# Attention on one core: four of 64 maxima tiles a unit go through ScalarE and GpSimd, and TensorE's key steps get a new order

### Which function is being tuned?

```python
# x: (4, 2048, 256); attention with 16 heads of 16
xn = layernorm(x)
q, k = rope(xn @ Wq.T), rope(xn @ Wk.T)
attn = softmax(q @ k.T / sqrt(16))        # (4, 16, 2048, 2048)
x = x + (attn @ v) @ w_out.T + b_out + feed_forward_1(xn)
xn = layernorm(x)
x = x + gated_scan_attention(xn) + feed_forward_2(xn)
```

### What does the change do?

The first M tile of every sixteen (key tiles 0, 4, 8 and 12 of a unit, `c` = 0) is no longer reduced by VectorE. ScalarE copies it from PSUM to SBUF, and GpSimd folds its 512 columns to 64 in three halvings; a halving takes the difference, clamps it at zero from below, and adds it back, which is a maximum. VectorE reduces the four folded tiles of a unit in one instruction, at the next unit's tile 0, and the steps that turn the maxima into rows move from tile 0 to tile 1. TensorE's order within a pair of key steps becomes the list `ORDER`: bursts of 384, 384 and 256 columns of the 1024, where they were of 340, 342 and 342, with other places among the S and M. GpSimd's copy of v moves to the middle of the odd unit before. TensorE waits for the row maxima at a unit's first S and no longer at its first M.

```diff
+        COPIED, STRIDE, N_COPIED = 0, 16, 4
+        FIRST_FOLDS = 2
+        ORDER = (("S", 0), ("M", 0), ("W", 384), ("M", 1), ("S", 1), ("M", 2), ("S", 2), ("S", 3), ("M", 3),
+                 ("W", 384), ("S", 4), ("M", 4), ("M", 5), ("S", 5), ("S", 6), ("M", 6), ("W", 256), ("S", 7),
+                 ("M", 7))
...
+        def copy_index(tile, c):
+            return (4 * tile + c - COPIED) // STRIDE
+
+        def is_copied(g_off, tile, c):
+
+            inside = (4 * tile + c - COPIED) % STRIDE == 0 and 0 <= copy_index(tile, c) < N_COPIED
+            return inside and (g_off > 1 or (g_off == 1 and tile >= AHEAD))
+
+        def fold_count(turn, g_off, i):
+
+            return turn * (PERIOD * N_COPIED) + (N_COPIED * (g_off - 2) + i + 1 + FIRST_FOLDS)
...
-            def burst(turn, j, kt, third):
-
-                if third == 0:
-                    weigh(turn, j, kt, 0, 340)
-                elif third == 1:
-                    weigh(turn, j, kt, 340, 512)
-                    weigh(turn, j, kt + 1, 0, 170)
-                else:
-                    weigh(turn, j, kt + 1, 170, 512)
+            def burst(turn, j, kt, q0, q1):
+
+                for i in range(2):
+                    a, b = max(q0 - 512 * i, 0), min(q1 - 512 * i, 512)
+                    if a < b:
+                        weigh(turn, j, kt + i, a, b)
...
-                pe.wait_ge(neg_loaded[j % 3], (turn * (PERIOD // 3) + (j // 3 + 1)) * (2 * 16))
                 for kt in range(0, KT, 2):
-                    for slot in range(8):
-                        u, tile = max_tile(j, kt + slot // 4)
-                        more = exists(turn, u)
-                        if more and slot % 2 == 0:
-                            max_scores(turn, u, tile, slot % 4)
-                        scores(turn, j, kt + slot // 4, slot % 4)
-                        if more and slot % 2 == 1:
-                            max_scores(turn, u, tile, slot % 4)
-                        if slot in (2, 5, 7):
-                            third = (2, 5, 7).index(slot)
-                            if kt > 0:
-                                burst(turn, j, kt - 2, third)
-                            elif j > 0:
-                                burst(turn, j - 1, KT - 2, third)
+                    weighed = 0
                     if is_last(turn, j) and kt == 8:
                         first_projection()
-
-            pe.wait_ge(ones_set, 3)
-            pe.wait_ge(ones_set_too, 1)
+                    for kind, n in ORDER:
+                        step = kt + n // 4
+                        if kind == "M":
+                            u, tile = max_tile(j, step)
+                            if exists(turn, u):
+                                max_scores(turn, u, tile, n % 4)
+                        elif kind == "S":
+                            if step == 0 and n == 0:
+                                pe.wait_ge(neg_loaded[j % 3], (turn * (PERIOD // 3) + (j // 3 + 1)) * (2 * 16))
+                            scores(turn, j, step, n % 4)
+                        else:
+                            if kt > 0:
+                                burst(turn, j, kt - 2, weighed, weighed + n)
+                            elif j > 0:
+                                burst(turn, j - 1, KT - 2, weighed, weighed + n)
+                            weighed += n
...
+            def copy_scores(turn, u, tile, c):
+
+                n = max_number(u, tile, c)
+                i = copy_index(tile, c)
+                if u > 2 or (u == 2 and i >= N_COPIED - FIRST_FOLDS):
+                    act.wait_ge(mx_folded, fold_count(turn, u - 1, i))
+                act.wait_ge(mx_full[n % NMX], max_count(turn, n) + 1)
+                copy(mx_copy[i][:, :], psum[:, NST + n % NMX, :]).then_inc(mx_free[n % NMX], 1)
...
-                for kt in range(KT):
+                for kt in range(0, KT, 2):
                     if kt == 2 and j > 0:
                         copy_output(turn, j - 1)
                     if is_last(turn, j) and kt in (6, 8):
                         attention_hi(0, (kt - 6) // 2)
                     if is_last(turn, j) and kt == 14:
                         residual_normal(0, 0)
-                    for c in range(4):
-                        exponentials(turn, j, kt, c)
+                    for kind, n in ORDER:
+                        step = kt + n // 4
+                        if kind == "S":
+                            exponentials(turn, j, step, n % 4)
+                        elif kind == "M":
+                            u, tile = max_tile(j, step)
+                            if exists(turn, u) and is_copied(u, tile, n % 4):
+                                copy_scores(turn, u, tile, n % 4)
...
+            def folded_maxima(turn, g_off):
+
+                i0 = N_COPIED - FIRST_FOLDS if g_off == 1 else 0
+                dve.wait_ge(mx_folded, fold_count(turn, g_off, N_COPIED - 1))
+                tile, c, every = COPIED // 4, COPIED % 4, STRIDE // 8
+                row, chunk = KT // 2 * max_head(c) + tile // 2, max_chunk(tile, c)
+                rows = slice(row + every * i0, row + every * (N_COPIED - 1) + 1, every)
+                v.tensor_reduce(max_part[g_off % 3][:, rows, chunk], mx_fold[g_off % 2][:, i0:N_COPIED, :],
+                                AX.X, ALU.max).then_inc(folds_read, 1)
...
-                    maxima(turn, g_off, tile, c)
-                    if tile == 0 and g_off > 0:
+                    if not is_copied(g_off, tile, c):
+                        maxima(turn, g_off, tile, c)
+                    if tile == 0 and c == 3 and g_off > 1:
+                        folded_maxima(turn, g_off - 1)
+                    if tile == 1 and g_off > 0:
...
+            def fold(dst, src, width):
+
+                g_.tensor_tensor(mx_half[:, 0:width], src[:, 0:width], src[:, width:2 * width], ALU.subtract)
+                pool.drain()
+                g_.tensor_scalar(mx_half[:, 0:width], mx_half[:, 0:width], FLOAT_MAX, 0.0, ALU.min, ALU.max)
+                pool.drain()
+                last = g_.tensor_tensor(dst, mx_half[:, 0:width], src[:, width:2 * width], ALU.add)
+                pool.drain()
+                return last
+
+            def fold_scores(turn, u, tile, c):
+
+                n, i = max_number(u, tile, c), copy_index(tile, c)
+                src = mx_copy[i]
+                pool.wait_ge(mx_free[n % NMX], max_count(turn, n) + (1 + OPEN))
+                fold(src[:, 0:256], src, 256)
+                fold(src[:, 0:128], src, 128)
+                if u > 2:
+                    pool.wait_ge(folds_read, turn * PERIOD + (u - 2))
+                fold(mx_fold[u % 2][:, i, :], src, FOLD).then_inc(mx_folded, 1)
+
```

More of the change, by code:

```diff
@@ L34 @@
 RSQRT_SEED = 0x5F3759DF
+FLOAT_MAX = 3.4028234663852886e38
 OPEN, OPEN_DMA = 1, 16
@@ L112, in build @@
         neg_t = [sb(f"neg_t{j}", [P, 32]) for j in range(NOUT)]
+        FOLD = 64
+        mx_copy = [sb(f"mx_copy{i}", [P, 512]) for i in range(4)]
+        mx_half = sb("mx_half", [P, 256])
+        mx_fold = [sb(f"mx_fold{i}", [P, 4, FOLD]) for i in range(2)]
         below_last = words[first] + words[attn]
@@ L200, in build @@
         mx_full, mx_free = sems("mx_full", NMX), sems("mx_free", NMX)
+        mx_folded, folds_read = sem("mx_folded"), sem("folds_read")
         pv_done = sems("pv_done", NP)
@@ L771, in unit @@
             def unit(turn, j):
-                pe.wait_ge(neg_loaded[j % 3], (turn * (PERIOD // 3) + (j // 3 + 1)) * (2 * 16))
                 for kt in range(0, KT, 2):
-                    for slot in range(8):
-                        u, tile = max_tile(j, kt + slot // 4)
-                        more = exists(turn, u)
-                        if more and slot % 2 == 0:
-                            max_scores(turn, u, tile, slot % 4)
-                        scores(turn, j, kt + slot // 4, slot % 4)
-                        if more and slot % 2 == 1:
-                            max_scores(turn, u, tile, slot % 4)
-                        if slot in (2, 5, 7):
-                            third = (2, 5, 7).index(slot)
-                            if kt > 0:
-                                burst(turn, j, kt - 2, third)
-                            elif j > 0:
-                                burst(turn, j - 1, KT - 2, third)
+                    weighed = 0
                     if is_last(turn, j) and kt == 8:
                         first_projection()
-            pe.wait_ge(ones_set, 3)
-            pe.wait_ge(ones_set_too, 1)
+                    for kind, n in ORDER:
[14 more added lines that the diff above has]
+                            weighed += n
             run_units(pe, unit)
             xn_transposes2(Banks(pe, ring3, "head", 0), 0, 0)
-            for third in range(3):
-                burst(LOOP, 3, KT - 2, third)
+            burst(LOOP, 3, KT - 2, 0, 1024)
             end_phase(pe, 2)
@@ L1161, in shift_rows @@
```

(19 more changed lines are left out.)

### What did one profiled run look like?

The page is one execution under the profiler, slowest core; times in us unless marked ns, Lnnn a source line. Parts: engine busy times, 40 slices in busy tenths (PEclk is TensorE's granted clock), DMA queues, the critical chain, the costliest instruction groups (busy, mean ns, idle before and its releaser), DMA issues.

```text
span 3567.2 us, 81840 instructions
## 1 busy us (share of the span) xinstructions
PE 3432.6 (96%) x29136; PEld 1792.5 (50%) x29136; DVE 3284.9 (92%) x6290; ACT 2626.5 (74%) x4874; POOL 676.7 (19%) x383
## 2 busy tenths in 40 slices
PE   7999799999999999999999999999999998999996
PEld 5666444444444444444444444444444445878785
DVE  8999699999999999999999999999999974778785
ACT  2333258888888888888888888888888885555653
POOL 6889500000000000000000000000000002455554
PEclk9999779999999999999999999999999999999998
DMA  4444601121111122111111211111121120112110
GB/s 144 135 135 123 148 3 24 31 34 24 24 24 24 24 33 33 24 23 25 23 24 30 36 23 24 25 24 24 31 35 24 24 63 29 53 55 72 49 60 24
DMA packets 92139, 159.12 MB, mean 45 GB/s; under 512 B 18624, under 2 KB 54944, under 8 KB 85344
## 3 DMA queue, kind: packets, MB, share of 16 engines
q1 hardware_dynamic: 91744, 153.86, 19.5%
HBM read 93.01 MB, written 60.82 MB: 43 GB/s over the span
## 4 chain that ended last, share of the span: by engine, by line
PE 73%; issue 7%; POOL 6%; DVE 4%; ACT 3%; POOLq 3%; DVEq 2%; DMA 1%; SPq 0%; ACTq 0%
PE psum L718 31%; PE psum L696 21%; PE psum L705 19%; POOLq L1378 3%; POOL parts L1383 1%; POOL r_cos L1379 1%; POOL r_sin L1377 1%; PE psum L633 1%; POOL x_in L1387 1%; DVE psum L1273 1%; DVE stats L1214 1%; ACT xn L944 1%; ACT z L944 1%; DVEq L1212 1%; DVEq L1306 1%
## 5 line engine op out<-in xcount | busy, mean ns | idle before, releaser
L1151 DVE TENSOR_REDUCE max_part<-psum 128x1 f32<-128x512 f32 x4096 | 2469.3, 679 | 26.8 <-PE psum L696 26.8
L923 ACT ACTIVATE probs<-psum 128x512 f32<-128x512 f32 x4096 | 2154.2, 597 | 329.4 <-PE psum L705 325.4
L696 PE MATMUL psum<-k_stk,q_stk 48*128 48x512 f32 x4096 | 1494.3, 456 | 33.4 <-DMA k_stk<-scratch_k 21.7
L705 PE MATMUL psum<-q_stk,k_stk 50*128 50x512 f32 x4096 | 1461.0, 451 | 2.3 <-ACT probs L923 2.3
L718 PE MATMUL psum<-probs,v_head 128*32 128x340 f32 (+3 forms) x16384 | 1209.6, 390 | 0.1
L696 PEld LDWEIGHTS psum<-k_stk,q_stk 48*128 48x128 f32 x4096 | 659.9, 187 | 566.3 <-issue 415.5
L705 PEld LDWEIGHTS psum<-q_stk,k_stk 50*128 50x128 f32 x4096 | 651.3, 185 | 436.5 <-ACT probs L923 388.1
L718 PEld LDWEIGHTS psum<-probs,v_head 128*32 128x32 f32 x16384 | 376.8, 108 | 463.9 <-issue 441.6
L1417 POOL COPY v_head<-v_all 128x512 f32 (+1 forms) x32 | 19.7, 616 | 2340.1 <-ACT o_head L851 2340.1
L851 ACT ACTIVATE parts<-r_cos 128x512 fp32r<-128x512 f32 x64 | 40.1, 626 | 248.2 <-POOL r_cos L1379 248.2
L1005 ACT ACTIVATE q<-psum,col 128x512 f32<-128x512 f32 x64 | 44.2, 690 | 134.5 <-PE psum L633 134.5
(11 more groups left out here) (153 smaller groups left out, 3308.8 us busy)
## 6 DMA issues: line engine op xcount, KB each, us to landing
q_stk<-scratch_q SPq DMA_DIRECT2D x192, 128.0 KB, 4.3
k_stk<-scratch_k SPq DMA_DIRECT2D x192, 128.0 KB, 7.7
scratch_q<-parts SPq DMA_DIRECT2D x32, 512.0 KB, 3.6
scratch_k<-parts SPq DMA_DIRECT2D x32, 512.0 KB, 4.1
scratch_o<-o_head SPq DMA_DIRECT2D x256, 34.0 KB
x_in<-in_x SPq DMA_DIRECT2D x16, 512.0 KB, 3.9
scratch_x<-x_in SPq DMA_DIRECT2D x16, 512.0 KB, 2.9
a_raw<-scratch_o SPq DMA_DIRECT2D x32, 256.0 KB
```

What stands on the lines that cost most here:

```text
L696: mm(psum[:, NST + n % NMX, :], q_stk[buffer(u)][rows, q0:q0 + P].bitcast(F32R), k_stk[buffer(u)][rows, k0:k0 + 512].bitcast(F32R), start= ...
L705: mm(psum[:, n % NST, :], k_stk[buffer(j)][rows, kt * P:(kt + 1) * P].bitcast(F32R), q_stk[buffer(j)][rows, q0:q0 + 512].bitcast(F32R), st ...
L923: nc.scalar.activation(probs[kt % NP][:, c * 512:(c + 1) * 512], psum[:, n % NST, :], ACT.Exp, scale=HD ** -0.5).then_inc(st_free[n % NST], 1)
L1151: v.tensor_reduce(max_part[g_off % 3][:, row, chunk:chunk + 1], psum[:, NST + n % NMX, :], AX.X, ALU.max)\
```

### How fast was the old version?

| what | value |
|---|---|
| median of 3 runs | 3568.89 us (3564.14 to 3577.78) |
| the profiled execution's own time | 3569.04 us |
| its span | 3567.2 us |
| TensorE matmul busy | 3432.6 us, 96% |
| VectorE busy | 3284.9 us, 92% |
| ScalarE busy | 2626.5 us, 74% |
| GpSimd busy | 676.7 us, 19% |
| maxima, VectorE, 4096 of them | 2469.3 us busy |
| exponentials, ScalarE, 4096 of them | 2154.2 us busy |

### What was predicted before the run?

VectorE was taken to set the pace at 38.9 us a unit; with three engines within 2%, 4.70 us a pair made 37.6 us a unit, 1.3 us less for some 60 units, 75 us: 3495 us, range 3450 to 3575 us.

### What happened to the run time?

New time over old: 1.0099, so slower.

The kernel after takes 3606.14 us (3603.57 to 3610.62, 4 runs) against 3571.35 us (3564.14 to 3577.78, 4 runs) for the one before: a ratio of 1.0099, 95% interval 1.0075 to 1.0123, so about 35 us more. (The ratios in this document are estimated from all runs of a comparison, with their interval, and are not exactly the quotient of the two medians.) The profiled execution has a span of 3606.7 us against 3567.2 us.

A forecast was written before the change was run, and what follows sets the result against it.

The forecast's parts named there:

- The term that was put at nothing: Between units: the sum gave TensorE no wait for ScalarE's output copy, which counted only as 0.6 us of ScalarE's work.
- eight steady pairs of 4.70 us: Key-step pairs of a unit: 4.70 us each, 37.6 us a unit, 1.3 us less for some 60 steady units, 75 us.
- VectorE sets the pace: VectorE's maxima: 38.9 us a unit, loses 2.4 us of reductions, gains one of 0.3 us, could run at 36.8 us.
- If the last section of a pair, 1.78 us, were as quick as the second, 1.63 us, a pair would take 4.63 us.: TensorE between weighing bursts: both sections hold six key matmuls; at equal speed a pair takes 4.63 us, a unit 37.0 us.
- nearly full as well: ScalarE's work in a unit: 64 exponentials of 0.526, 0.6 for the output, 4 copies of about 0.53: 36.4 us.
- Same-head neighbours, my rival to the slower side: TensorE, two places a pair: 0.07 us allowed; rival 0.2 us each, kernel about 3650 us; slower by over 0.5%: chance 0.15.
- GpSimd off the path: GpSimd's folds of the copied tiles: off the path, four tiles early, so no time was put down for them.
- VectorE's extra reduction: VectorE, one reduction of 128x256 from SBUF a unit: estimated at 0.3 us, between 0.20 and 0.60 us of other sizes.

### Why was the prediction wrong?

I had forecast 3495 us, 74 us less than the kernel before; the measured change is about 35 us more.

**What made the kernel slower.** The attention goes through 64 units, each of eight pairs of key steps. Between the last weighing of a unit and the first of the next, which write one PSUM bank, ScalarE must copy the output out of it (0.60 us). TensorE's new order puts one more score matmul behind the last weighing, and the copy stands behind that matmul's exponential in ScalarE's list, and behind others still in hand: it begins 0.96 us after the bank is full, where it began 0.13 us after (0.47 us with that one exponential behind the copy). This is the larger part. TensorE also has four matmuls of scores and maxima to do meanwhile, 0.66 us, where it had six, 0.90 us. It waits for the copy 1.0 us, 30 times in 30 units, and the pair of key steps rises from 4.84 to 5.75 us. The others gain 0.37 us a unit together, which leaves 0.54 us x 64 = 35 us, the measured loss. It was isolated in both directions: the new order put alone into the kernel before took 3614.65 us with the same wait, and the kernel after with the output copied one tile's exponential earlier took 3579.39 us, and with the first weighing two matmuls later as well 3569.92 us, level with before.

**The term that was put at nothing.** My sum was eight steady pairs of 4.70 us, 37.6 us a unit; the single place a unit where TensorE depends on ScalarE's copy was left out. Measured were 39.2 us. Of the 1.6 us between, 1.05 stand in the pair with the output copy (5.75 against 4.70) and 0.52 in three later pairs (5.01, 4.81 and 4.80), at least the first of which VectorE stretches as it turns the row maxima; the other four were at 4.71. The old order passed the output copy with nothing to spare (the next weighing began 0.14 us behind the copy's end, the median of 31 units, and the matmuls in between filled the time), and the profile of before showed it only as ten short waits of weight loads, 2.8 us in 1200.

**"VectorE sets the pace", 38.9 us a unit down to 36.8 possible.** It was busy 1190.9 of 1200 us, and the reading was right as far as it went, but not what follows from it. (The 38.9 us also hold the pauses of TensorE every twelve units; without them a unit took 38.7 us, and its steady pairs 4.78 us, so 4.70 us was a gain of 0.08 us on such a pair and not of 0.16.) With its reductions cut short in four tiles a unit and nothing else changed, the kernel took 3539.43 us, 29 us less; every pair but the one with the output copy stopped at 4.78 us. The Trainium skill, "Perfetto Trace Analysis", section "Optimizing Scalar/DVE Operations", says that with VectorE saturated a move of some work to ScalarE or even GpSimd may make sense; here 29 us was all that relief of VectorE by itself gave in the old order.

**"If the last section of a pair, 1.78 us, were as quick as the second, 1.63 us, a pair would take 4.63 us."** A section runs from one weighing burst to the next. This reason failed too. The section of 1.78 us stayed at 1.78 us with VectorE relieved, and TensorE's weight loads for the scores then waited 212.9 of 1200 us for exponentials and not at all for maxima. I read this as the loop of TensorE and ScalarE through three score banks; no run changed the number of banks. The old order's floor is thus about 4.78 us a pair, 38.2 us a unit, 1% below the 38.7 us that the kernel before took.

**ScalarE "nearly full as well", 36.4 us.** The sum of its work was right and led astray. With copies, folds and the old order the kernel took 3652.94 us: a copy added about 0.40 us to its pair though ScalarE was idle 0.5 to 0.6 us of that pair, because the idle lies where it waits for TensorE and not where the copy is. The kernel after does take the copies at no visible cost (4.71 us with a copy and without), and there ScalarE copies behind the pair's first exponential and not ahead of it. With the copy ahead of it in nearly the same order of TensorE, pairs with a copy took 4.90 us and those without 4.62 to 4.64 us. So the copy's place in ScalarE's list seems to count at least as much as TensorE's order; no run moved it by itself. On top of the new order, copies and folds brought 3614.65 to 3606.14 us, some 8 us, and the intervals of the two overlap.

**Same-head neighbours, my rival to the slower side.** Two matmuls that use the same rows of the array stand behind each other in two places a pair; I had allowed 0.07 us a pair for them, and 0.4 us at the worst. The forecast of a possible loss named the wrong mechanism: with the heads alternating the kernel took 3612.16 us, the unit 39.24 us against 39.21, and the wait for the output copy stayed. The price itself stays open, as the pairs without a copy got 0.07 to 0.09 us shorter in that run. That a steady pair came out at 4.71 us against my 4.70 was chance: the three sections in the new order are 1.72, 1.23 and 1.76 us, with the bursts of 384 columns at 0.79 to 0.85 us where 340 took 0.71, and none of them is what I had added up.

**GpSimd off the path** was right, and so was the small size of VectorE's extra reduction, 0.41 us where I had estimated 0.3. Its folds of one tile end some 5.2 us after they begin and it is idle 4 to 5 us until the next; VectorE never waits for it in the 1200 us, and its reductions from PSUM take 681 ns against 676.

### What carries over to other kernels?

A saturated engine shows one limit. Before its relief is priced, cut its work on the chip with nothing moved elsewhere; if the pace stops at once, a loop of two other engines through few buffers stands right behind it. When bursts are moved within a steady order, look at the seam between units too: count what lies between the last writer of a bank, its copy out, and the next writer, and where that copy stands in its engine's list. A place that shows no wait can still have nothing to spare. Idle time of an engine can only take new work if the work is ready in the gap; otherwise it comes on top.

### What did the runs show that I had not expected?

**GpSimd in the way of one small VectorE operation.** From the groups of the kernel after, 1000 to 2200 us:

```profile
L1214 DVE TENSOR_TENSOR neg_hl<-neg_max,neg_hl 128x16 fp32r<-128x16 f32 x30 | 5.8, 192 | 0.0
```

This subtraction of two SBUF tiles took 160 ns in the kernel before and 192 ns now. The mean hides two cases: six of the 30 took 0.30 us, and the other 24 took 0.16 to 0.17. Each of the six began about 0.05 us behind a fold's subtraction on GpSimd, as the one at 1534.37 us behind that of 1534.32 to 1534.64. Of the 24, 22 began ahead of the fold's subtraction that they overlapped, and two 0.03 us behind it. The Trainium skill, "SBUF — State Buffer", section "Who interferes with whom", says that a VectorE instruction with two SBUF inputs contends with a GpSimd instruction that reads SBUF, and that VectorE's reductions never do. The trace agrees with it in the six; an overlap alone did not lengthen the others. The reductions from PSUM beside the same folds took 681 ns against 676. The cost is 0.03 us a unit, nothing here.

**The turns of the loop.** Twelve units make a turn, and between turns TensorE pauses. The chain of the kernel after, and then that of the one before, at the same turn:

```profile
1458.38 3.19 issue
1461.57 0.79 PE psum L728
...
1462.52 1.44 PE psum L741 x8
```

```profile
1448.01 2.35 issue
1450.36 0.49 PE psum L696
...
1451.51 0.71 PE psum L718 x8
```

The pause was longer, and behind it a burst of 384 columns took 1.44 us where others took 0.85. The granted clock was 0.61 from 1463 to 1470 us, a mean of its two levels, 1.2 and 2.4 GHz, and 1.00 in the kernel before from 1447 to 1456 us around its pause; at the next turn the kernel before had 0.74 from 1912 to 1922 us as well. From the first output copy to the last, the kernel after takes 41.4 us more than the one before; the 58 distances between copies that hold no pause make up 34.5 us of it, and the five that hold one 7.0 us.

By the pair times, the kernel with both moves of the output seam mended should be 64 x 0.18 = 12 us quicker than the one before, and it was level. Its pauses explain little of that: the five distances that hold one sum to 218.9 us against 217.2. One unit behind a pause took 41.8 us, with the granted clock at 0.50 for its first 7.7 us. The other 57 units average 38.58 us against 38.62, a gain of 0.04 us and not of 0.18, so the medians by place overstate it. What sets the rest stays open.
